# Second attention: maxima at an even pace in two turned rows, one context value product a head, low parts moved to GpSimd

## The chip, the cores and the metric

The kernel runs as one program on one core of a Trainium2 chip. The metric is the device time of one execution in microseconds. TensorE does the matrix products, VectorE, ScalarE and GpSimd the elementwise work, SyncE issues most DMAs. TensorE writes its results into eight banks of PSUM, each 128 rows by 512 floats.

## What is computed

Two attention layers, each followed by an MLP, on 4 batches. Layer 0 attends from 512 tokens to 64 context rows. Layer 1, whose attention the change touches, takes the tokens as queries; its keys and values come from the 64 context rows and the tokens themselves, with 16 heads of 32 columns:

```
B, P, K, H, NH = (4, 512, 64, 512, 16)
h = jnp.concatenate([x, latents], axis=1)
q = (latents @ q_w + q_b).reshape(b, k_len, NH, DH)
kv = (h @ kv_w + kv_b).reshape(b, p + k_len, NH, DH, 2)
attn = jnp.einsum('bkhd,bnhd->bhkn', q, kmat) / DH
attn = jnp.where(full_mask[:, None, None, :], attn, -jnp.inf)
attn = jax.nn.softmax(attn.astype(jnp.float32), axis=-1).astype(q.dtype)
attn_out = jnp.einsum('bhkn,bnhd->bkhd', attn, v).reshape(b, k_len, H)
attn_out = attn_out @ out_w + out_b + residual
```

(In the call `x` is the context and `latents` the 512 tokens.) All in float32. The kernel gets the precision of float32 from a fast format by splitting each operand into a high part and a low part (the value minus its high part) and adding up three products of them, for values and probabilities in one stacked product.

## The kernel before, in words

The stages follow one another: attention 0, MLP 0, attention 1, MLP 1. In attention 1 (about 751 to 1385 us of the span) three batches run in a loop and the last is written out after it. A batch has 4 groups of 4 heads (`c` from 0 to 3), and a group 20 steps (`STEPS`, line 67): per head `j` five key tiles `t`, of which 0 to 3 hold 128 tokens each and tile 4 (`TT`) the 64 context rows. In a step `i` of group `c`, with running number `n = 20 c + i`:

- TensorE makes the scores of the tile (L2064), keys down, 512 queries across, into bank 4 or 5, when the exponential of step n - 2 is done.
- ScalarE takes the exponential twice: L1156 writes it rounded, as high part, into slot n % 5 of `ph`, and L1157 writes it full into `pf`.
- The low part `pl = pf - ph` is made by VectorE (`split_lo`, L1331) or by GpSimd (L894). `lo_by_pool` decides: GpSimd has tiles 1 and 3, and the context tile of every second head.
- Four steps later (`LAG`) TensorE adds the tile to the head's output with two products, one by `ph` (L2079) and one by `pl` (L2080). The stationary operand holds the head's values, high and low side by side, and a column of ones. On the context tile both have 64 rows.
- After a head's last tile ScalarE copies the bank (`o_out`, L1162), VectorE adds the low half (`o_sum`, L1602), and SyncE moves the row of sums away.

The softmax needs the largest score of each query first. `max_step` makes the scores of the next group the other way, queries down (L2042, and four narrow products on the context tile, L2046), into bank 2 or 3, and VectorE reduces them (L1570, L1573). Two banks alternate, so product m waits for the reduction of m - 2. `max_items` sets the place: the 20 of the next group in steps 2 to 15, one or two a step. `max_join` (L1579) takes the minimum of token and context part (they are stored negated), `max_turn` (L2053) turns the 128 x 16 result in step 17, `max_turned` (L1586) copies it into `nT`, and SyncE (`max_row`, L565) writes it as one row into the query operand `QS`, where the scores subtract it. The scores of the next group wait for that DMA (`maxed`).

Between this work `fillers` places the projections of later groups: Q and K in parts of two or three products (L2029) and the context keys KC in one piece; group 1 also turns the tokens of the next batch (`nT0` to `nT3`, L2006; `nC`, L2010). Each result goes to bank 0 or 1, alternating, and the order of `results` says which one must be free: ScalarE takes the high part, VectorE the low part, then the bank is free. Q and K parts go to memory and come back stacked (`parts`, `stack`), two groups ahead.

After group 3 comes the tail: the value projections `nV0` to `nV4` of the next batch (L2025), the inverse sums (`B0` to `B3`, L2099, L2102), scaling and splitting on VectorE and ScalarE, and the output projection (L2088). In the last batch there are none of the next batch's projections; there GpSimd also splits eight MLP weight blocks, one every five steps from group 2 on (DMA L760/L764, L749, L753), and in group 3 of every batch adds the bias to four residual tiles (L907). The engines run their instructions in the order written; the waits are on semaphores.

## Time and profile before

| | us |
|---|---|
| median of 3 runs | 1783.35 (1782.95 to 1785.82) |
| profiled execution, its own time | 1778.49 |
| its span, first to last instruction | 1776.7 |
| TensorE busy | 1605.4 |
| VectorE busy | 1003.3 |
| ScalarE busy | 688.9 |
| GpSimd busy | 544.1 |

How to read it: PE is TensorE (PEld its loads of the stationary operand), DVE VectorE, ACT ScalarE, POOL GpSimd; L2064 is line 2064 of the kernel. In the views of waits a row says which instruction stood idle until which other ended. In the busy time by stretch a row has the stretch and its length, then busy us and count of PE, PEld, DVE, ACT and POOL, then TensorE's granted clock as a share of 2.4 GHz, the DMA share and GB/s. In shapes such as 128*65 128x512 the first pair is rows and columns of the stationary operand, the second the moving one. A product's duration includes its way through the array, so the time between two starts is what it costs.

### The profile page before, as it was taken

To read this page: it belongs to the slowest core of one execution; us is meant where nothing else is said; L and a number is where in the kernel's file an instruction comes from. 1 tells how busy PE (TensorE), PEld (TensorE's weight loads), DVE (VectorE), ACT (ScalarE), POOL (GpSimd) and SP (SyncE) were. 2 spreads that over 40 slices of the span, in tenths; PEclk is the share of its full clock that TensorE was granted. 3 is DMA by queue.
4 is the path that set the end of the run, shared out by engine and by line. 5 is a ranking of instruction groups with operands and counts; after the bars stand their busy time and mean duration, and the time that the engine had idled before them with its cause. 6 is when DMAs were issued, how large, how long until landed. Compare 5 with 4: busy or idle time off the path is not lost.

```text
span 1776.7 us, 23169 instructions
## 1 busy us (share of the span) xinstructions
PE 1605.4 (90%) x7017; PEld 1202.6 (68%) x7017; DVE 1003.3 (56%) x1625; ACT 688.9 (39%) x1243; POOL 544.1 (31%) x543
## 2 busy tenths in 40 slices
PE   5778787899999999798998999899988899999998
PEld 4667676667787787566666566566653677787886
DVE  4665656564333333487857776786788574333333
ACT  3533333341111112176737755773777432111111
POOL 3231236502122231343513432342358311303000
PEclk9888998999999999898999999999897999999999
DMA  5001104500010032522312322332221510101011
...
DMA packets 60410, 126.18 MB, mean 71 GB/s; under 512 B 9989, under 2 KB 10378, under 8 KB 60322
## 3 DMA queue, kind: packets, MB, share of 16 engines
...
q8 instruction: 31, 0.51, 0.1%
q14 instruction: 57, 0.47, 0.1%
HBM read 90.25 MB, written 34.60 MB: 70 GB/s over the span
## 4 chain that ended last, share of the span: by engine, by line
PE 72%; DVE 13%; issue 7%; ACT 5%; DMA 1%; SPq 1%; POOL 1%; DVEq 0%; ACTq 0%; POOLq 0%
PE bank L2181 19%; PE bank L2193 18%; PE bank L2029 5%; DVE RA L1331 4%; PE bank L2025 3%; PE bank L2079 3%; DVE FA L1570 3%; PE bank L2064 3%; PE bank L2080 3%; PE bank L2088 3%; PE bank L2042 2%; PE bank L1827 2%; PE bank L1851 2%; PE bank L2046 2%; PE bank L1902 1%
## 5 line engine op out<-in xcount | busy, mean ns | idle before, releaser
L2193 PE MATMUL bank<-W,RA 128*128 128x512 f32 x1536 | 378.1, 397 | 6.0 <-DVE RA L1331 5.6
L2181 PE MATMUL bank<-RA,W 128*128 (+1 forms) x1536 | 374.8, 396 | 2.9 <-issue 2.4
L2193 PEld LDWEIGHTS bank<-W,RA 128*128 128x128 f32 x1536 | 286.2, 188 | 77.6 <-DVE RA L1331 10.0
L2181 PEld LDWEIGHTS bank<-RA,W 128*128 128x128 f32 x1536 | 286.9, 188 | 75.1 <-issue 6.1
L894 POOL TENSOR_TENSOR RA<-FA,RA 128x512 fp32r<-128x512 f32 (+1 forms) x160 | 216.6, 1358 | 373.0 <-ACT FA L1157 372.7
L1223 ACT ACTIVATE FA<-bank,cols 128x512 f32<-128x512 f32 x128 | 88.2, 689 | 540.8 <-PE bank L2181 540.7
L1331 DVE TENSOR_TENSOR RA<-FA,RA 128x512 fp32r<-128x512 f32 (+1 forms) x292 | 260.8, 893 | 33.2 <-ACT FA L1157 25.9
L1729 DVE CAST RA<-FA 128x512 fp32r<-128x512 f32 x128 | 62.8, 490 | 357.3 <-ACT FA L1223 357.3
L1156 ACT ACTIVATE RA<-bank 128x512 fp32r<-128x512 f32 (+1 forms) x320 | 193.3, 604 | 165.0 <-PE bank L2064 162.7
L1570 DVE TENSOR_REDUCE FA<-bank 128x1 f32<-128x512 f32 x256 | 168.9, 685 | 63.4 <-PE bank L2042 62.5
L1157 ACT ACTIVATE FA<-bank 128x512 f32<-128x512 f32 (+1 forms) x320 | 192.7, 602 | 0.0
L2064 PE MATMUL bank<-RA 98*128 98x512 f32 (+1 forms) x320 | 139.6, 438 | 9.6 <-ACT FA L1157 5.1
L2079 PE MATMUL bank<-RA 128*65 128x512 f32 (+1 forms) x320 | 138.5, 433 | 7.9 <-DVE RA L1331 4.9
L2029 PE MATMUL bank<-RA,W 128*128 128x512 f32 (+1 forms) x576 | 140.8, 361 | 1.9 <-DVE RA L1331 1.6
L1331 DVE TENSOR_TENSOR RA<-bank,RA 128x512 fp32r<-128x512 f32 (+1 forms) x124 | 83.0, 680 | 95.1 <-ACT RA L951 33.0
L2080 PE MATMUL bank<-RA 128*65 128x512 f32 (+1 forms) x320 | 132.9, 415 | 0.0
L2029 PEld LDWEIGHTS bank<-RA,W 128*128 128x128 f32 x576 | 95.0, 191 | 36.3 <-issue 12.2
L753 POOL TENSOR_TENSOR W<-raw,W 128x512 fp32r<-128x512 f32 (+1 forms) x88 | 108.3, 1231 | 7.3
L2042 PE MATMUL bank<-RA 97*128 97x512 f32 x256 | 96.6, 416 | 13.7 <-issue 6.5
L1764 DVE TENSOR_TENSOR FA<-bank,FA 128x512 f32 (+1 forms) x128 | 86.8, 690 | 38.3 <-PE bank L2193 37.7
L2064 PEld LDWEIGHTS bank<-RA 98*128 98x128 f32 (+1 forms) x320 | 59.3, 185 | 57.1 <-ACT FA L1157 32.6
L749 POOL TENSOR_SCALAR W<-raw 128x512 fp32r<-128x512 f32 (+1 forms) x88 | 57.8, 657 | 109.8 <-PE bank L2193 51.5
...
## 6 DMA issues: line engine op xcount, KB each, us to landing
...
```

The source lines that it names most:

```text
L894: pool.tensor_tensor(pl[0:m, r, :], pf[0:m, r, :], ph[0:m, r, :].bitcast(F32), ALU.subtract).then_inc(p_lo_pool, 1)
L1156: act.activation(ph[0:m, r, :], src, ACT.Exp, scale=SCALE1)
L1157: act.activation(pf[0:m, r, :], src, ACT.Exp, scale=SCALE1).then_inc(p_exp, 1)
L1331: dve.tensor_tensor(dst, src, hi.bitcast(F32), ALU.subtract).then_inc(sem_, 1)
L1570: dve.tensor_reduce(nm_main[:, TT * j + t:TT * j + t + 1], bank[2 + i % 2][:, :], AX_X, ALU.max, negate=True).then_inc(mm_free, 1)
L2029: op = pe.matmul(dst[:, 0:m], W[:, "QK".index(kind[0]), a, k, c * P:(c + 1) * P], src[:, d, k, :], start=start, stop=stop)
L2042: pe.matmul(bank[2 + i % 2][:, :], QS[0:ROWMAX, c % 2, j, t * P:(t + 1) * P], KS[0:ROWMAX, c % 2, j, 0:S], start=True, stop=True).then_inc ...
L2064: pe.matmul(bank[4 + n % 2][0:m, :], KS[0:ROWMAX + 1, c % 2, j, t * P:t * P + m], QS[0:ROWMAX + 1, c % 2, j, :], start=True, stop=True).th ...
L2079: pe.matmul(o, v, ph[0:m, n % PRING, :], start=(t == 0), stop=False)
L2080: pe.matmul(o, v, pl[0:m, n % PRING, :], start=False, stop=(t == TT)).then_inc(pv_step, 1)
L2181: op = pe.matmul(bank[FC1_BANK[i]][:, :], W[:, slot, a, k, i * P:(i + 1) * P], yT_[:, ds(b * (2 * KT * S) + (d * KT + k) * S, S)], start=( ...
L2193: op = pe.matmul(bank[4 + t][:, :], gs[:, a, i, t * P:(t + 1) * P], W[:, slot + 1, d, i, :], start=(i == 0 and a == 0 and d == 0), stop=(i ...
```

## The change

- `lo_by_pool`: GpSimd makes the low parts of tiles 0 to 3 of every head, VectorE those of the context tile. A group has 16 and 4 in place of 10 and 10.
- Context tile: its low part goes into rows 64 to 127 of `ph` (`lo_place`), its values stand doubled in rows 64 to 127 of `VP` (one more ScalarE copy and one more VectorE subtraction for `V4`), and one product over 128 rows replaces the two over 64.
- Maxima: one a step. A group's first 13 run in steps 7 to 19 of the group before (`SHIFT = 7`), its last 7 in steps 0 to 6 of its own. Each pair of heads is joined, turned and written as a row by itself: heads 0 and 1 in step 17 of the group before, heads 2 and 3 in step 7 of their own; the scores of head 2 wait for the second row. In the last batch, group 2 makes its own last 7 and then all 20 of group 3, two a step, turned in steps 12 and 17. Ahead of the loop 13 maxima are made in place of 20.
- Projections: Q in steps 0 to 5, K in 8 to 13, KC in two parts in 14 and 15; in group 1 Q in 0 to 2, K in 3 to 5, KC in 8, the turned tokens in 9, 11, 13, 15 and 18.

```
+SHIFT = 7
...
-def max_items(i):
-    return range(max(i - 2, 0) * 10 // 7, min(max(i - 1, 0) * 10 // 7, NSTEP)) if i < 16 else range(0)
+def max_items(c, i, last):
+    if last and c == G - 1:
+        return []
+    if i < SHIFT:
+        return [(c, NSTEP - SHIFT + i)]
+    if last and c == G - 2:
+        return [(c + 1, 2 * (i - SHIFT) + m) for m in range(2)] if i < TURN else []
+    return [(c + 1, i - SHIFT)]
+
+def max_turns(c, last):
+    if last and c == G - 1:
+        return {}
+    if last and c == G - 2:
+        return {SHIFT: (c, 1), (SHIFT + TURN) // 2: (c + 1, 0), TURN: (c + 1, 1)}
+    return {SHIFT: (c, 1), TURN: (c + 1, 0)}
...
-    spans = ((1, 5), (6, 5), (11, 1)) if turns else ((1, 6), (7, 5), (12, 1))
+    spans = ((0, 3), (3, 3), (8, 1)) if turns else ((0, 6), (8, 6), (14, 2))
...
-        plan += [(s0, 1, f"nT{k}") for k, s0 in enumerate((12, 13, 15, 18))] + [(19, 1, "nC")]
+        plan += [(s0, 1, f"nT{k}") for k, s0 in enumerate((9, 11, 13, 15))] + [(18, 1, "nC")]
...
-    return t in (1, 3) or (t == TT and j % 2 == 0)
+    return t < TT
...
+        def lo_place(n):
+            return ph[C:P, n % PRING, :] if STEPS[n % NSTEP][1] == TT else pl[:, n % PRING, :]
...
+                        if SHIFT in turned:
+                            turned_row(SHIFT)
                         if ahead:
                             wait_apart(sp, (pb_free, at(0, b, USES, use1(f"{pre}Q{nc_}", last) + 1)))
                             parts(0, nb, nc_)
                         sums(HG * c)
+                        if (SHIFT + TURN) // 2 in turned:
+                            turned_row((SHIFT + TURN) // 2)
                         if ahead:
                             pair(0, (0,))
+                        sums(HG * c + 1)
+                        if ahead:
                             wait_apart(sp, (pb_free, at(0, b, USES, use1(f"{pre}KC{nc_}", last) + 1)))
                             parts(1, nb, nc_)
-                        sums(HG * c + 1)
...
+                        if TURN in turned:
+                            turned_row(TURN)
...
+                        if t == TT:
+                            act.activation(VP[C:P, t, :, 0:HD], src, ACT.Copy)
...
+                        if t == TT:
+                            dve.tensor_tensor(VP[C:P, t, :, HD:2 * HD], values_, hi_.bitcast(F32), ALU.subtract)
...
-                        if i == 0:
-                            wait_apart(pe, (maxed[c % 2], at(0, b, 32, 16 * (c // 2 + 1))))
+                        if t == 0 and j % 2 == 0:
+                            wait_apart(pe, (maxed[c % 2][j // 2], at(0, b, 32, 16 * (c // 2 + 1))))
...
-                        pe.matmul(o, v, ph[0:m, n % PRING, :], start=(t == 0), stop=False)
-                        pe.matmul(o, v, pl[0:m, n % PRING, :], start=False, stop=(t == TT)).then_inc(pv_step, 1)
+                        op = pe.matmul(o, v, ph[:, n % PRING, :], start=(t == 0), stop=(t == TT))
+                        if t < TT:
+                            op = pe.matmul(o, v, pl[:, n % PRING, :], start=False, stop=False)
+                        op.then_inc(pv_step, 1)
```

How the instructions stand, at three places. VectorE, a head's share of group 2 in the loop, before: L1331 is a low part, L1570 and L1573 are maxima, L1602 is a head's sum.

```order
L1570 TENSOR_REDUCE FA<-bank2 128x1
L1568 REGISTER_ALU
L1570 TENSOR_REDUCE FA<-bank3 128x1
L1331 TENSOR_TENSOR RA<-FA,RA 128x512
L1568 REGISTER_ALU
L1570 TENSOR_REDUCE FA<-bank2 128x1
L1568 REGISTER_ALU
L1570 TENSOR_REDUCE FA<-bank3 128x1
L1568 REGISTER_ALU
L1573 TENSOR_REDUCE FA<-bank2 128x4
L1601 REGISTER_ALU
L1602 TENSOR_TENSOR FA<-bank7,FA 32x512
```

The same engine after, with the lines of the changed kernel (L1372 low part, L1613 and L1616 maxima, L1646 head's sum):

```order
L1372 TENSOR_TENSOR RA<-FA,RA 64x512
L1645 REGISTER_ALU
L1646 TENSOR_TENSOR FA<-bank6,FA 32x512
L1611 REGISTER_ALU
L1616 TENSOR_REDUCE FA<-bank2 128x4
L1611 REGISTER_ALU
L1613 TENSOR_REDUCE FA<-bank3 128x1
L1611 REGISTER_ALU
L1613 TENSOR_REDUCE FA<-bank2 128x1
L1611 REGISTER_ALU
L1613 TENSOR_REDUCE FA<-bank3 128x1
```

The low parts of tiles 0 to 3 are gone from this queue, one maximum stands in each step, and the context low part (64 rows) and the head's sum stand behind one another ahead of the next four maxima.

TensorE, group 1 in the loop, before, from the first transpose of tokens (L2006) to the second: one step with its scores (L2064), two maxima (L2042) and two value products.

```order
L2006 MATMUL bank0<-ident,FA 128x128 x4
L2064 MATMUL bank5<-RA 128x512
L2040 REGISTER_ALU
L2042 MATMUL bank3<-RA 128x512
L2040 REGISTER_ALU
L2042 MATMUL bank2<-RA 128x512
L2079 MATMUL bank7<-RA 65x512
L2080 MATMUL bank7<-RA 65x512
L1992 REGISTER_ALU
L2006 MATMUL bank1<-ident,FA 128x128 x4
```

After, the two steps that end in the third transpose (L2054), from the maximum of the first on; the second transpose, into bank 1, stands two rows above the piece. L2113 is scores, L2090 a maximum, L2127 and L2129 value products.

```order
L2088 REGISTER_ALU
L2090 MATMUL bank3<-RA 128x512
L2122 REGISTER_ALU
L2127 MATMUL bank7<-RA 65x512
L2129 MATMUL bank7<-RA 65x512
L2113 MATMUL bank5<-RA 128x512
L2088 REGISTER_ALU
L2090 MATMUL bank2<-RA 128x512
L2124 REGISTER_ALU
L2127 MATMUL bank7<-RA 65x512
L2040 REGISTER_ALU
L2054 MATMUL bank0<-ident,FA 128x128 x4
```

A step has one maximum, the transposes are two steps apart, and the context tile (the lone L2127) has a single value product.

GpSimd, group 3 of the last batch, before: an MLP weight block (L764, L749, L753) among low parts (L894) and a residual addition (L907).

```order
L894 TENSOR_TENSOR RA<-FA,RA 128x512
L907 TENSOR_TENSOR FA<-FA,brow 128x512
L894 TENSOR_TENSOR RA<-FA,RA 128x512
L764 DMA raw<-in_L_xattn_mlp_w_dram 128x512
L749 TENSOR_SCALAR W<-raw 128x512
L753 TENSOR_TENSOR W<-raw,W 128x512
L894 TENSOR_TENSOR RA<-FA,RA 128x512
```

After, with L933 the low part and L946 the residual addition:

```order
L933 TENSOR_TENSOR RA<-FA,RA 128x512 x2
L946 TENSOR_TENSOR FA<-FA,brow 128x512
L933 TENSOR_TENSOR RA<-FA,RA 128x512 x2
L803 DMA raw<-in_L_xattn_mlp_w_dram 128x512
L788 TENSOR_SCALAR W<-raw 128x512
L792 TENSOR_TENSOR W<-raw,W 128x512
L933 TENSOR_TENSOR RA<-FA,RA 128x512 x2
```

There are four low parts a head between the same other work, where there were two or three.

## Rows read from the trace of the kernel before

**Rows 1.** The page, part 1: engine, busy us, share of the span, instructions.
```profile
PE 1605.4 (90%) x7017; PEld 1202.6 (68%) x7017; DVE 1003.3 (56%) x1625; ACT 688.9 (39%) x1243; POOL 544.1 (31%) x543
```

**Rows 2.** Busy time by stretch: third batch's groups and tail, last batch's end.
```profile
1080.59:1111.86 31.27, 27.26 (x122) 17.77 (x120) 24.98 (x37) 22.50 (x45) 12.78 (x10) 1.00 0.27 96
1111.86:1148.78 36.92, 32.64 (x150) 22.11 (x150) 27.21 (x42) 25.99 (x52) 13.91 (x11) 0.95 0.25 76
1148.78:1179.98 31.20, 29.04 (x129) 18.86 (x129) 26.57 (x41) 24.23 (x49) 12.95 (x11) 1.00 0.39 124
1179.98:1210.02 30.04, 28.14 (x127) 18.61 (x127) 25.10 (x39) 22.85 (x46) 17.36 (x13) 1.00 0.29 93
1210.02:1244.62 34.60, 33.04 (x134) 22.67 (x134) 18.67 (x25) 8.76 (x15) 3.79 (x3) 1.00 0.20 61
1310.10:1378.90 68.80, 56.77 (x167) 27.36 (x167) 56.50 (x74) 48.68 (x93) 55.27 (x49) 0.80 0.21 65
```

**Rows 3.** TensorE's waits in the third batch: releaser, total us, times, longest.
```profile
PE bank L2046 <- DVE FA L1570: 5.2, 7, 0.9
...
PE bank L2006 <- DVE FA L1560: 2.5, 2, 1.3
...
PE bank L2042 <- DVE FA L1570: 1.1, 1, 1.1
...
PE bank L2064 <- DMA RA<-rows_: 0.9, 2, 0.5
...
PE bank L2042 <- DMA RA<-k_parts: 0.5, 1, 0.5
```

**Rows 4.** Timeline of TensorE, one wait: start us, us, line, shapes, idle before.
```profile
928.63 0.40 PE L2042 MATMUL bank<-RA 97*128 97x512 f32 x1
929.68 0.63 PE L2046 MATMUL bank<-RA 97*128 97x64 f32 x4 [0.65 <-DVE FA L1570]
```

**Rows 5.** Timeline of TensorE: ordinary value products, then a context pair.
```profile
926.08 0.40 PE L2079 MATMUL bank<-RA 128*65 128x512 f32 x1
...
926.55 0.62 PE L2029 MATMUL bank<-RA,W 128*128 128x512 f32 x2
...
930.24 0.44 PE L2079 MATMUL bank<-RA 64*65 64x512 f32 x1
...
930.52 0.39 PE L2080 MATMUL bank<-RA 64*65 64x512 f32 x1
...
930.85 0.49 PE L2029 MATMUL bank<-RA,W 128*128 128x512 f32 x1
```

**Rows 6.** Timeline of ScalarE, two exponentials back to back.
```profile
1045.27 0.62 ACT L1157 ACTIVATE FA<-bank 128x512 f32<-128x512 f32 x1
1045.74 0.63 ACT L1156 ACTIVATE RA<-bank 128x512 fp32r<-128x512 f32 x1
```

**Rows 7.** Single lines: count, duration ns min/median/max, first and last start.
```profile
L894 POOL TENSOR_TENSOR RA<-FA,RA x160: 1262/1287/1822, 754.4 to 1371.7; 128x512 fp32r<-128x512 f32 x128, 64x512 fp32r<-64x512 f32 x32
...
L1331 DVE TENSOR_TENSOR RA<-FA,RA x292: 424/693/1826, 33.7 to 1766.7; 128x512 fp32r<-128x512 f32 x128, 64x512 fp32r<-64x512 f32 x16, 128x256 fp32r<-128x256 f32 x2
...
L1331 DVE TENSOR_TENSOR RA<-bank,RA x124: 425/692/693, 18.4 to 1477.9; 128x512 fp32r<-128x512 f32 x116, 128x256 fp32r<-128x256 f32 x4, 64x512 fp32r<-64x512 f32 x4
...
L1579 DVE TENSOR_TENSOR FA<-FA x16: 175/176/1204, 746.4 to 1336.2; 128x16 f32<-128x16 f32 x16
...
L907 POOL TENSOR_TENSOR FA<-FA,brow x16: 1274/1726/1744, 856.2 to 1369.4; 128x512 f32<-128x512 f32 x16
```

**Rows 8.** Timeline of TensorE: the turned row; the output product in the tail.
```profile
1044.67 0.28 PE L2053 MATMUL bank<-ident,FA 128*16 128x128 f32 x1
...
1069.31 0.93 PE L2088 MATMUL bank<-W,RA 128*128 128x512 f32 x3 [0.61 <-DVE RA L1331]
```

**Rows 9.** TensorE's waits in the last batch, 1244.62 to 1378.9.
```profile
PE bank L2046 <- DVE FA L1570: 6.7, 6, 1.9
```

**Rows 10.** Timeline of GpSimd in the last batch, first MLP weights.
```profile
1315.51 0.62 POOL L749 TENSOR_SCALAR W<-raw 128x512 fp32r<-128x512 f32 x1 [3.32 <-DMA raw<-in_L_xattn_mlp_w_dram]
```

111 lines of the change are left out of this document (61 added, 50 removed).

## The prediction

> **What bounds the kernel now.** I read the page's first two sections, then the busy time by stretches, then what TensorE waited for, then the timeline around one such wait, and last the rows of the instructions that change. TensorE is the busiest engine by far [rows 1]. The change touches the second attention alone: its three looped batches (some 164 us each, from the first score product of one to that of the next), the last batch, written out after the loop, and the few products ahead of them. The stretches [rows 2] cut the third batch into its four groups of heads and its tail: 31.3, 36.9, 31.2, 30.0 and 34.6 us. In the groups TensorE is busy for 27.3 to 32.6 us, VectorE for 25 to 27, ScalarE for 22 to 26, GpSimd for 13 to 17. So TensorE is the bound, and VectorE stands close behind and makes it wait: TensorE's waits in this batch [rows 3] are led by the maxima (6.3 us in 8 waits). Group 1 is long because transposes of the next tokens wait for a bank that VectorE frees late (2.5 us).
>
> A wait costs more than its idle column: the end of a product is modelled. The product of a maximum that waited starts 1.05 us after the one before it [rows 4], where an ordinary start follows after 0.23. So 0.82 us are lost and 0.65 are shown: I add 0.17 to each wait.
>
> **Part 1, the single context product.** A head's context tile now has two value products over 64 rows. They take from 930.24 to 930.85, 0.61 us [rows 5], while an ordinary pair over 128 rows takes 0.47 (926.08 to 926.55). They become one product over 128 rows, high part above, low part below. Its price has no row; it lies between 0.23 (an ordinary product) and 0.33 (the dearer of the two of today). I take 0.25, since the change of shape goes with the 64 rows: 16 x 0.36 = 5.8 us a batch, all on TensorE. What the rows show of 64 rows (0.28 and 0.33 between starts instead of 0.23) fits a rule: the Trainium skill, TensorEngine Tiling (Array Packing), Key Properties, says that a change of tiling mode drains the engine. By the rule 0.25 holds; without it the saving would be 16 x 0.23 = 3.7.
>
> The doubled values of the context tile cost one more ScalarE copy (0.48 to the next start [rows 6]) and one more VectorE subtraction (0.69 [rows 7]) a batch, in the tail. Nothing covers them: the output product starts late by 0.61 because of just this VectorE subtraction [rows 8]. +1.1 us a batch.
>
> **Part 2, even maxima.** Today 20 maxima of a group stand in steps 2 to 15, one or two a step, and VectorE reduces each of them beside its low parts; two banks hold them, so TensorE waits. Spread at one a step over 20 steps, and with fewer low parts on VectorE, these waits go: 6.3 + 8 x 0.17 = 7.7 us. The transposes of group 1 now stand two steps apart, in place of one after the other: 2.5 + 2 x 0.17 = 2.8 us. The maxima begin at step 7, long after their stacked rows land: 0.5 + 0.17 = 0.7 us. In steps 16 to 19 no projection runs, and a step there is paced by ScalarE's two exponentials, 0.97 us [rows 6], against 0.24 + 0.47 of TensorE; a maximum of 0.23 fits into that slack. 16 such steps a batch make at most 3.7 us; ScalarE also has head sums to move there, so I take 2.0.
>
> What comes in: the row of maxima is turned twice. One more transpose is 0.28 us [rows 8], with the score product behind it up to 0.47: 4 x 0.47 = 1.9 us a batch. The row is needed three steps after its transpose at step 17 as now, and today that wait is 0.9 us in two times [rows 3]; the same now stands at steps 7 to 10. Between 0 and 0.7 us each, I take 4 x 0.3 = 1.2. On SyncE the first row is moved ahead of the parts of Q, whose stacks are needed much later; the second stands behind the parts of K, one issue, which is inside that 0.7.
>
> **Part 3, who makes the low parts.** VectorE made 10 in a group, GpSimd 10; now GpSimd makes 16 and VectorE the four of the context tiles. GpSimd takes 1.287 us in the median (1.262 to 1.822), VectorE 0.69 from a bank but up to 1.826 with both inputs in SBUF [rows 7]: they get in each other's way. GpSimd: 16 x 1.29 = 20.6 us in groups of about 28, in group 3 also four residual additions of 1.73 [rows 7], 27.5 in all. It fits, with a lag of four steps (4 us and more) between the exponential and its product. VectorE: from 25 to 27 us of a group six low parts go, at 0.69 to 1.8 each, 1.0 as a middle; two more turned rows come; about 20 to 21 stay, in 28. But its queue gets a bunch at every fifth step: the context low part, which first waits for its exponential and often for GpSimd to end, then the head's sum; the next maximum stands behind both, and TensorE two maxima later. The joins too have both inputs in SBUF (175 ns, once 1204 [rows 7]), with TensorE's transpose behind them. New waits: between nothing and all 7.7 us back; I take 2.0.
>
> Sum for a looped batch: -5.8 - 7.7 - 2.8 - 0.7 - 2.0 + 1.1 + 1.9 + 1.2 + 2.0 = -12.8 us; three of them -38.4.
>
> **The last batch.** Groups 0 and 1 win 8 x 0.36 = 2.9 and nearly all of this batch's maxima waits, 6.7 + 6 x 0.17 = 7.7 [rows 9], and pay about 2.6 for rows and new waits: -8. Groups 2 and 3 go another way: GpSimd also splits MLP weights and is working for 55.3 us of the 68.8 from group 2 to the last value product [rows 2], and it idles 3.3 us for the first weights [rows 10]. It gets 12 more low parts, 32 for 20, at the 1.26 of an undisturbed one [rows 7]: 55.3 + 15.1 + 3.3 = 73.7, less about 2.5 since fewer of VectorE's operations stretch it, and 1 us of value products behind: 72.2 against 68.8. +3.5 us, between 0 and +12 (at 1.5 a low part). Here the new bound is GpSimd. Last batch: -4.5.
>
> Ahead of the loop seven of 20 maxima go: 7 x 0.23 = 1.6 and a wait or two, -2.
>
> **Total:** -38.4 - 4.5 - 2 = -44.9 us. The profiled execution has a span of 1776.7 and a time of 1778.5; the median of the runs is 1783.35. I take the sum off the median: 1738.
>
> **Rivals.** (a) The port gives it back. The rows show VectorE's two-input operations [rows 7] held up by GpSimd for up to 1.1 us, never those from a bank. GpSimd will be at work for three quarters of a group instead of two fifths, so each context low part and join meets it, and the maxima behind them wait. If the maxima waits return whole: 3 x (7.7 - 2.0) + 7 = +24, 1762. For it: VectorE is still at work for three quarters of the group, in order, with two banks. Against it: the maxima come at one a step, so 1.7 us of delay is under the two steps of slack. The Trainium skill says the same of the mechanism (SBUF - State Buffer, Who interferes with whom): a VectorE instruction with two SBUF inputs and a GpSimd instruction that reads SBUF block one another for the whole instruction; it speaks against giving GpSimd the work, and by it case (a) holds if all 16 context parts are late.
> (b) Hardly a new wait: without the 1.2 and 2.0 in each batch, the 3.5 of GpSimd and 3 more at the start: -44.9 - 9.6 - 6.5 = -61, 1722. For it: every group has slack on all engines but TensorE.
> (c) Slower: GpSimd becomes the bound in every group. Its low part would have to take 1.9 us in the mean: groups of 30.4, 31, 30.4 and 37.4 (16 x 1.9, in group 3 with 4 x 1.75), +1 for each looped batch in all; the end of the last batch 32 x 1.9 + 29.5 of other work (55.3 - 20 x 1.29) + 3.3 + 1 = 94.6 for 68.8, and -6 in its first half and ahead of the loop: 3 + 26 - 6 = +23, 1806. It decides from about 1.75 us on. Against it: the longest of 160 is 1.82, the median 1.29.
> (d) The change does not act: the products are bound by something that I don't see, such as ScalarE's pace (20 x 0.97 + 4 x 0.48 + about 1.7 = 23 us a group; it would have to be 31). 1783.
>
> **How the numbers follow.** Chances: forecast 0.51 (its own range 1727 to 1750), (a) 0.20, (b) 0.20, (c) 0.05, (d) 0.03, the rest 0.01. The ends: at the low one (b) with the whole 3.7 in place of 2.0, 1716; at the high one (a) with 3 more of GpSimd, 1766. A measurement of this kernel can tell 0.2%, 3.6 us, from no change: faster 0.92, same 0.03, slower 0.05.
>
> **What would show it.** Right: in a looped batch the waits of TensorE for the maxima fall under 2 us; the groups come to 27 to 31 us, group 1 loses most; one context product a head at about 0.25; GpSimd's low part under 1.4 in the mean; the stretch from group 2 of the last batch on is not shorter, with TensorE waiting for GpSimd there; the tail is 0.5 to 1 us longer. Wrong: TensorE's waits for the maxima or for the low parts are as large as before (a, c); GpSimd's mean is over 1.6 (c); scores waiting for the turned row over 1 us a time.

## The result, and the profile of the changed kernel

| | before | changed |
|---|---|---|
| median time, us | 1781.8 (9 runs, 1777.9 to 1785.8) | 1771.7 (9 runs, 1768.2 to 1778.6) |
| ratio to before, 95% interval | | 0.995 (0.993 to 0.997) |
| profiled execution: time, span, us | 1778.5, 1776.7 | 1768.3, 1766.5 |
| looped batches, first score product to the next batch's, us | 165.1, 164.1, 164.0 | 156.9, 159.3, 160.8 |
| last batch, first to last score product, us | 127.2 | 138.0 |

The kernel became 0.5% faster, by 10 us, where I had forecast 45 us and a range that ends at 1766. Twenty-two of the missing 35 us are in the three looped batches, fifteen in the last batch; the start of the kernel was three better than forecast. The forecast was taken off an earlier median of before (1783.35); off the 1781.8 of these runs it would be 1737.

The first lines are page part 1 (engine, busy us, share of the span, instructions), then the busy time by stretch that answers to [rows 2]: the third batch's four groups and tail, and the last batch from group 2 to the last value product. Columns: stretch and length, busy us of TensorE, its weight loads, VectorE, ScalarE and GpSimd, then the granted clock of TensorE, the DMA share and GB/s.

```profile
PE 1580.4 (89%) x6969; PEld 1207.2 (68%) x6969; DVE 930.5 (53%) x1565; ACT 692.6 (39%) x1247; POOL 650.4 (37%) x639
...
1062.49:1093.84 31.35, 25.17 (x121) 17.82 (x119) 19.80 (x33) 23.57 (x46) 20.48 (x16) 1.00 0.27 96
1093.84:1126.41 32.57, 30.76 (x147) 21.86 (x147) 22.52 (x39) 25.28 (x51) 20.25 (x16) 0.95 0.29 87
1126.41:1156.76 30.35, 26.57 (x127) 18.96 (x127) 21.27 (x36) 24.95 (x49) 20.87 (x17) 0.99 0.40 127
1156.76:1185.78 29.02, 27.04 (x123) 19.35 (x124) 19.73 (x34) 21.93 (x43) 22.83 (x18) 0.95 0.25 76
1185.78:1223.27 37.49, 34.43 (x135) 23.91 (x133) 20.31 (x28) 9.51 (x16) 2.77 (x3) 0.95 0.22 72
1284.91:1368.28 83.37, 67.26 (x177) 34.98 (x178) 51.80 (x73) 48.54 (x92) 65.86 (x60) 0.65 0.18 54
```

Group 1 lost 4.3 us as forecast and VectorE fell from 27.2 to 22.5 us in it, and TensorE lost some 2 us of busy time in group 0 and group 2. But the groups did not shrink by what TensorE has less to do, the tail grew from 34.6 to 37.5, and the end of the last batch from 68.8 to 83.4. Look at the granted clock too: the same group 1 took 31.01 us at 1.00 in the second batch (935.81 to 966.82) and 32.57 at 0.95 here, with the same instructions. So a stretch in which the clock fell to its lower level (1.2 instead of 2.4 GHz) for part of the time costs 1.6 us on top of the wait that stands ahead of it.

TensorE's waits in the third batch, which answer to [rows 3] (what waited, releaser, total us, times, longest):

```profile
PE bank L2113 <- DMA RA<-rows_: 5.6, 3, 3.2
PE bank L2101 <- DVE FA L1623: 3.9, 4, 1.2
PE bank L2138 <- DVE RA L1372: 1.9, 1, 1.9
PE bank L2090 <- DVE FA L1613: 1.5, 1, 1.5
...
PE bank L2090 <- DVE FA L1616: 0.6, 1, 0.6
```

The maxima waits went from 6.3 us to 2.1, about as forecast. In their place stand three others: scores that wait for the turned row (0.9 before), the transpose that waits for the join (none shown before), and the output product in the tail (0.6 before, [rows 8]). Maxima and join together are 6.0 us, hardly less than the maxima were before.

One wait for the row, at the end of the second batch's group 0 (2.9 us; the longest in the third batch is 3.2), first on SyncE (DMA issues: start, us, tile), then on TensorE (idle before and releaser in brackets):

```profile
931.88 0.35 SPq L575 DMA_DIRECT2D k_parts<-FA  x1
932.41 0.73 SPq L594 DMA_DIRECT2D RA<-rows_  x1
```

```profile
931.33 0.41 PE L2090 MATMUL bank<-RA 97*128 97x512 f32 x1
931.57 0.39 PE L2127 MATMUL bank<-RA 128*65 128x512 f32 x1
931.80 0.40 PE L2113 MATMUL bank<-RA 98*64 98x512 f32 x1
...
932.51 0.40 PE L2129 MATMUL bank<-RA 128*65 128x512 f32 x1
935.81 0.47 PE L2113 MATMUL bank<-RA 98*128 98x512 f32 x1 [2.91 <-DMA RA<-rows_]
```

The parts of K are 576 KB, the turned row is 4 KB and is issued half a microsecond behind them. The score product that needs the row starts 3.4 us after its issue, when the parts are through. The order of the two is that of the kernel before. What the change moved is the distance: there the parts left 2.8 us ahead of the row (SyncE at the same place of the third batch), since KC was projected in step 12 and not in 14 and 15.

```profile
1107.20 0.34 SPq L546 DMA_DIRECT2D k_parts<-FA  x1
...
1109.96 0.57 SPq L565 DMA_DIRECT2D RA<-rows_  x1
```

The same lines of TensorE show that the single context product costs what I took: the product at 931.57 is a head's context product, and the next starts 0.23 us later.

Last, single lines of the second attention (count, duration min/median/max in ns) and the wait of the last batch from group 2 on:

```profile
L933 POOL TENSOR_TENSOR RA<-FA,RA x256: 1255/1290/1727, 748.8 to 1361.8; 128x512 fp32r<-128x512 f32 x128
...
L1623 DVE TENSOR_TENSOR FA<-FA x32: 166/599/1208, 738.0 to 1322.2; 128x8 f32<-128x8 f32 x32
```

```profile
PE bank L2127 <- POOL RA L933: 12.7, 8, 4.6
```

GpSimd's low part kept its 1.29 us; the join of the maxima went from 0.176 to 0.599 us in the median, and TensorE waits 12.7 us for GpSimd in the last two groups.

### The profile page after: what moved, and what is told of

Its sections match the earlier page's. It is cut to its first block, busy times and chain, and to the rows that moved or that the text cites. A ratio compares the mean times of both kernels' runs of the same rounds, so it can differ in the third digit from the quotient of the medians.

```text
span 1766.5 us, 23408 instructions
## 1 busy us (share of the span) xinstructions
PE 1580.4 (89%) x6969; PEld 1207.2 (68%) x6969; DVE 930.5 (53%) x1565; ACT 692.6 (39%) x1247; POOL 650.4 (37%) x639
## 4 chain that ended last, share of the span: by engine, by line
PE 69%; DVE 12%; issue 8%; ACT 6%; DMA 2%; POOL 2%; DVEq 0%; ACTq 0%; SPq 0%; POOLq 0%
PE bank L2231 19%; PE bank L2243 18%; PE bank L2077 6%; DVE RA L1372 3%; PE bank L2113 3%; PE bank L2138 3%; PE bank L2090 3%; PE bank L2073 2%; PE bank L2127 2%; PE bank L1875 2%; PE bank L2129 2%; PE bank L1899 2%; DMA RA<-rows_ 2%; PE bank L1950 1%; POOL RA L933 1%
## 5 line engine op out<-in xcount | busy, mean ns | idle before, releaser
L933 POOL TENSOR_TENSOR RA<-FA,RA 128x512 fp32r<-128x512 f32 x256 | 330.0, 1302 | 255.3 <-ACT FA L1198 253.1
L2243 PEld LDWEIGHTS bank<-W,RA 128*128 128x128 f32 x1536 | 286.3, 188 | 78.4 <-DVE RA L1372 11.3
L2231 PEld LDWEIGHTS bank<-RA,W 128*128 128x128 f32 x1536 | 287.0, 188 | 75.1 <-issue 6.2
L1613 DVE TENSOR_REDUCE FA<-bank 128x1 f32<-128x512 f32 x256 | 175.0, 688 | 135.0 <-PE bank L2090 130.1
L2113 PE MATMUL bank<-RA 98*128 98x512 f32 (+1 forms) x320 | 143.2, 447 | 26.0 <-DMA RA<-rows_ 21.0
L1372 DVE TENSOR_TENSOR RA<-FA,RA 128x512 fp32r<-128x512 f32 (+2 forms) x196 | 151.1, 771 | 12.6 <-ACT FA L1198 4.2
L2127 PE MATMUL bank<-RA 128*65 128x512 f32 x320 | 136.7, 427 | 13.0 <-POOL RA L933 12.7
L1372 DVE TENSOR_TENSOR RA<-bank,RA 128x512 fp32r<-128x512 f32 (+1 forms) x124 | 82.8, 680 | 84.2 <-ACT RA L990 32.8
L2077 PEld LDWEIGHTS bank<-RA,W 128*128 128x128 f32 x576 | 99.5, 195 | 37.1 <-DVE FA L1598 7.2
L2090 PE MATMUL bank<-RA 97*128 97x512 f32 x256 | 105.2, 419 | 14.6 <-issue 7.5
L2129 PE MATMUL bank<-RA 128*65 128x512 f32 x256 | 107.3, 419 | 0.0
L2113 PEld LDWEIGHTS bank<-RA 98*128 98x128 f32 (+1 forms) x320 | 60.7, 190 | 63.3 <-issue 34.6
```

The lines of the kernel that those rows point to most:

```text
L933: pool.tensor_tensor(lo_place(n), pf[0:m, r, :], ph[0:m, r, :].bitcast(F32), ALU.subtract).then_inc(p_lo_pool, 1)
L1372: dve.tensor_tensor(dst, src, hi.bitcast(F32), ALU.subtract).then_inc(sem_, 1)
L1613: dve.tensor_reduce(nm_main[:, TT * j + t:TT * j + t + 1], bank[2 + i % 2][:, :], AX_X, ALU.max, negate=True).then_inc(mm_free, 1)
L2077: op = pe.matmul(dst[:, 0:m], W[:, "QK".index(kind[0]), a, k, c * P:(c + 1) * P], src[:, d, k, :], start=start, stop=stop)
L2090: pe.matmul(bank[2 + i % 2][:, :], QS[0:ROWMAX, c % 2, j, t * P:(t + 1) * P], KS[0:ROWMAX, c % 2, j, 0:S], start=True, stop=True).then_inc ...
L2113: pe.matmul(bank[4 + n % 2][0:m, :], KS[0:ROWMAX + 1, c % 2, j, t * P:t * P + m], QS[0:ROWMAX + 1, c % 2, j, :], start=True, stop=True).th ...
```

## The experiments

Three suspicions stood after this: the order on SyncE, GpSimd's share at the end of the last batch, and the doubled values in the tail. A fourth, the join, came from the waits. Then the parts of the change themselves were to be priced. All medians are of runs on the same chip as runs of before (1780 to 1783 us in these); so a difference between the medians of two versions is good to some 3 us. Intervals are 95%. Stretches and waits are those of one profiled run of each version.

### The three suspected costs, one at a time

**The turned row ahead of the parts of K.**

```diff
                         sums(HG * c + 1)
+                        if TURN in turned:
+                            turned_row(TURN)
                         if ahead:
                             ...
                             parts(1, nb, nc_)
-                        if TURN in turned:
-                            turned_row(TURN)
```

> The changed kernel with one edit: on SyncE the turned row of step 17 is issued ahead of the K parts (576 KB) and not behind them. Theory Q (queue): the 4 KB row, issued 0.5 us behind the K parts, lands only when that transfer is through (3.2 us and not 1.8), and TensorE stands 2.9 us at the start of a group, in 11 groups. With the row first the wait falls to 0.8 us or less, step 19 of a group from 4.0 to 2 us, the whole by 11 x 2.3 = 25 us to about 1746, 0.980 of before. Theory J (join): the row is late because its join and transpose are late behind VectorE; then the wait stays above 2 us and the time within 5 us of 1771.

Measured: 1757.9 us, ratio 0.986 (0.984 to 0.988), 14 us less than the changed kernel. The waits for the row fell to between 2.6 and 3.1 us a batch (in all from 21.0 to 10.9), the batches to 153.3, 157.1 and 159.1. The order matters, and two lines moved on one queue win more than the whole change did. It brought less than I expected: a row is late in two or three places a batch and not in every group, and five of the fifteen stretches of the loop (four groups and a tail, three times) are still at 0.91 to 0.95.

**GpSimd's share in groups 2 and 3 of the last batch** (10 low parts a group instead of 16):

```diff
-def lo_by_pool(i):
+def lo_by_pool(i, last=False):
     j, t = STEPS[i % NSTEP]
+    if last and i >= 2 * NSTEP:
+        return t in (1, 3) or (t == 2 and j % 2 == 0)
     return t < TT
```

> The changed kernel with one edit: in groups 2 and 3 of the last batch GpSimd makes 10 low parts a group (tiles 1 and 3, tile 2 of every second head), VectorE the other 10. Theory G (GpSimd is the bound there): groups 2 and 3 come back from 76 us to 62 to 66, the whole falls by 10 to 14 us to about 1760, 0.987 of before. Rival C: these groups are long because two maxima a step and a halved clock make TensorE the bound; then they stay over 72 us and the time is within 4 us of 1771.

Measured: 1768.3 us (1756.3 to 1769.2), ratio 0.990 (0.986 to 0.994). In the profiled run groups 2 and 3 took 33.7 and 32.7 us instead of 39.7 and 36.6, 10.0 us less; the median moved by only 3.4. In the profiled run the rest was lost where the edit changes nothing: the first score product of the second attention starts at 750.7 us for 746.3, and from the last one to the end are 412.3 us for 405.2 (405.6 in the version below that has this edit and two more).

**The doubled context values made late**, by one VectorE copy behind the work of the tail; the first context value product of a batch waits for it:

```diff
-                        if t == TT:
-                            act.activation(VP[C:P, t, :, 0:HD], src, ACT.Copy)
...
-                        if t == TT:
-                            dve.tensor_tensor(VP[C:P, t, :, HD:2 * HD], values_, hi_.bitcast(F32), ALU.subtract)
...
+                def double_values(nb, b, last=False, first=False):
+                    dve.wait_ge(pb_free, at(0, b, USES, use1(f"nV{TT}", last, first) + 1))
+                    dve.tensor_copy(VP[C:P, TT, :, 0:2 * HD], VP[0:C, TT, :, 0:2 * HD]).then_inc(v_double, 1)
```

> The changed kernel with one edit: the second half of the doubled context values is made by one VectorE copy at the end of the tail, off the way of the output products, instead of a ScalarE copy and a VectorE subtraction ahead of them. Theory: the two operations make TensorE wait 1.9 us for VectorE in the tail, and the output products behind that wait run at a lower granted clock: the step and tail fall from 36 to 38 us to 34.6 to 35, the wait to 0.6, and the time by 3 x 2.3 = 7 to 1764. Rival: only the 1.1 us of the two operations come back, 1768, and the copy's own wait at the first context tile of the batch can eat that.

Measured: 1769.1 us (1767.2 to 1772.1), ratio 0.993 (0.991 to 0.996): 2.6 us less than the changed kernel, hardly more than can be told. Yet the tail did what was expected, in all three batches:

```profile
1032.18:1066.88 34.70, 32.97 (x135) 1.00 0.25 78
```

(the row is the second batch's tail; the columns here and below, where not said otherwise: busy us of TensorE alone, then granted clock, DMA share, GB/s). The tail fell by 2.8 us in the second and third batch, but the three batches together took 478.0 us for 477.0. Group 3 became longer: TensorE waits for the join there, and its clock is at 0.89 to 0.94 where the changed kernel had 1.00 in two of three. What was won in the tail was lost in waits a group away.

### All three together

> The changed kernel with three edits: the row ahead of the K parts; the share of the last batch as in the run on it; and the context values are doubled by one VectorE copy in the gap behind the last low part of the tail, in place of the ScalarE copy and the VectorE subtraction ahead of the output projection. Theory: the three causes add up, 25 + 12 + 3 x (1.9 of wait and 1.5 of halved clock in the output product) = 47 us below 1771.7: 1725, 0.968 of before. If they hide behind one another, it is above 1740.

Measured: 1736.2 us (1732.6 to 1738.2), ratio 0.974 (0.972 to 0.976). The third batch and the end of the last:

```profile
1054.54:1084.18 29.64, 25.20 (x120) 1.00 0.25 90
1084.18:1115.16 30.98, 29.16 (x147) 1.00 0.28 84
1115.16:1144.31 29.15, 26.55 (x126) 1.00 0.40 133
1144.31:1172.57 28.26, 25.78 (x123) 1.00 0.32 98
1172.57:1207.24 34.67, 32.91 (x134) 1.00 0.25 77
1263.33:1335.88 72.55, 58.83 (x176) 0.76 0.23 70
```

The looped batches take 151.8, 152.9 and 152.7 us, the last 121.6: together 41 us less than before, where the sum of the forecast has 43. And the fifteen stretches of the loop (four groups and a tail, three times) are all at a granted 1.00, where six of the changed kernel's are at 0.95, and three of the kernel before (0.87, 0.95 and 0.95, each a group 1). Alone the three edits gave 13.8, 3.4 and 2.6 us, together 35.5: 15.7 us belong to none of them. That figure is loose: by means in place of medians it is 12, and with four runs an edit I estimate its uncertainty at 10 us.

**Each undone again.** If those 15.7 us are stretches at the lower clock that begin where waits lie close together, each edit must cost more undone than it gave alone. Undone here: the row behind the parts of K again, and all full tiles of the last two groups to GpSimd again (the diffs above, backwards).

> The version at 1736 with one of its three edits undone: the second turned row stands behind the parts of K again on SyncE's queue. The three edits alone gave 13.8, 3.4 and 2.6 us, together 35.5, so 15.7 are theirs only in company. Theory: one late row costs itself and the stretch at the lower granted level behind it, and a stretch begins only where waits lie close together; so undoing the row costs more here than the 13.8 it gave alone, 18 to 28 us: looped batches of 158 to 161 us, 1755 to 1764. Rival: the row's price is its wait alone, 1.6 us in four places a batch: 22 less what is hidden, 1750 or less, with no group below a granted 1.00.

Measured: 1756.6 us (1752.4 to 1758.2), ratio 0.984 (0.983 to 0.986): +20.3 us for one DMA's place in a queue (18 if each version is set against its own runs of before), against 13.8 when it alone was mended. The two are not clear of one another. The last looped batch, groups 0 to 2:

```profile
1061.78:1094.30 32.52, 26.74 (x120) 0.93 0.25 92
1094.30:1127.96 33.66, 31.85 (x146) 0.91 0.28 84
1127.96:1159.15 31.19, 26.54 (x126) 1.00 0.39 123
```

Group 1 has the same instructions in both: 29.2 us busy at 1.00, 31.9 at 0.91. In the rival's account no group would have fallen below 1.00; here four of the fifteen stretches did. That the late row brings such stretches is what these two traces show; how it does is open.

> The version at 1736 with another of its three edits undone: GpSimd makes all low parts of full tiles in the last two groups of the last batch too. Theory: GpSimd is the bound there and nowhere else, so these two groups take 75 to 77 us instead of 65.6, the looped batches stay at 152 to 153, and the time is 1745 to 1748. Rival: as when that edit was made alone, only 3.4 us of it reach the end, since what follows has slack: 1739 to 1741.

Measured: 1747.6 us (1745.4 to 1748.5), ratio 0.980 (0.978 to 0.981): +11.3 us (9 against its own runs of before), against 3.4 when it alone was mended. The looped batches stay at 153.0, 152.7 and 153.7 us. The two groups took 74.6 us for 65.6, so this cost is the size that the traces showed (10.0 us in the two groups), and the 3.4 was the exception; the single edit's runs spread from 1756 to 1769, and one of its four shows the whole gain. So undoing the edits one by one does not prove that each is worth more in company.

### The parts of the change, one at a time

**The single context product alone**, on the kernel before, with GpSimd's 10 low parts on full tiles only:

```diff
 def lo_by_pool(i):
     j, t = STEPS[i % NSTEP]
-    return t in (1, 3) or (t == TT and j % 2 == 0)
+    return t in (1, 3) or (t == 2 and j % 2 == 0)
...
-                        pe.matmul(o, v, ph[0:m, n % PRING, :], start=(t == 0), stop=False)
-                        pe.matmul(o, v, pl[0:m, n % PRING, :], start=False, stop=(t == TT)).then_inc(pv_step, 1)
+                        op = pe.matmul(o, v, ph[:, n % PRING, :], start=(t == 0), stop=(t == TT))
+                        if t < TT:
+                            op = pe.matmul(o, v, pl[:, n % PRING, :], start=False, stop=False)
+                        op.then_inc(pv_step, 1)
```

> The kernel before with the single context product alone; of the low parts GpSimd keeps 10 a group (tiles 1 and 3, tile 2 of every second head), the maxima and projections stand as before. If the product costs about 0.25 and the pair 0.61 on TensorE's path: 3 x (5.8 - 1.1) + 2.9 = 17 us less, 1765, 0.990 of before. If TensorE's time in the groups is set by its waits for VectorE, the saved 0.36 us turns into longer waits and it is within 4 us of before; the tail 1 to 2 us longer in each looped batch either way.

Measured: 1783.2 us (1779.9 to 1787.0), ratio 1.001 (1.000 to 1.003): nothing. The last looped batch, groups 1 to 3 and tail (all five engines as above):

```profile
1114.95:1151.71 36.76, 31.01 (x145) 22.03 (x146) 27.76 (x42) 25.95 (x52) 13.31 (x11) 0.94 0.24 77
1151.71:1184.21 32.50, 29.83 (x127) 20.21 (x126) 26.37 (x42) 24.99 (x50) 12.93 (x10) 0.91 0.38 119
1184.21:1212.74 28.53, 26.52 (x123) 18.19 (x123) 24.13 (x39) 22.08 (x44) 15.67 (x13) 1.00 0.30 97
1212.74:1248.52 35.78, 32.90 (x132) 22.55 (x133) 20.11 (x27) 9.59 (x16) 4.28 (x3) 1.00 0.19 59
```

Against [rows 2], group 3 is 1.5 us shorter, but group 2 is 1.3 longer at a granted 0.91, and the tail 1.2 longer, where the doubled values stand. TensorE has less to do and waits for the same VectorE: its waits for the maxima and the join came to 5.2 and 2.7 us in this batch.

**Without the even maxima**, but with the single product and GpSimd's full share (the diff above, and):

```diff
-    return t in (1, 3) or (t == TT and j % 2 == 0)
+    return t < TT
```

> The kernel before with the single context product and with all low parts of full tiles made by GpSimd, but with the maxima where they were, one or two a step in steps 2 to 15, and one row. Theory: the crowding of the maxima is what cancels the 16 x 0.36 us of the single product (as in the run with the small share, 1783), and VectorE's relief takes only part of it away: waits for maxima of 3 to 6 us a batch stay, looped batches of 161 to 163 us, and the last batch pays GpSimd's wait: 1773 to 1783. Rival: VectorE's load was the whole cause: the waits for maxima go, looped batches of 155 to 158 us and 1760 to 1768, about the changed kernel or better, and even maxima bring nothing.

Measured: 1769.6 us (1766.3 to 1775.8), ratio 0.993 (0.991 to 0.996). That is the changed kernel's time: as they were put in, with their second row behind the parts of K, the even maxima brought nothing that these runs can tell. What moved the kernel was VectorE's relief (1783.2 without it).

**The share undone in the changed kernel** (10 and 10 in every group):

```diff
-    return t < TT
+    return t in (1, 3) or (t == 2 and j % 2 == 0)
```

> The changed kernel with one part undone: GpSimd makes 10 low parts of a group as before (tiles 1 and 3, and tile 2 of every other head), VectorE the other 10; even maxima, two rows and the single context product stay. Theory: the even maxima do the work in the loop and the larger share of GpSimd only adds its own wait in groups 2 and 3 of the last batch. So the looped batches stay at 157 to 161 us, the last two groups fall from 76.3 to about 66 us as when the share was cut there alone, and the time is 1762 to 1770. Rival: VectorE's queue is what held the maxima, and with 10 low parts a group it holds them again: TensorE waits over 5 us a batch for maxima and joins, looped batches of 161 to 164 us, 1775 to 1785.

Measured: 1794.5 us (1786.6 to 1796.7), ratio 1.006 (1.003 to 1.008): 23 us more than the changed kernel and slower than before. The rival was right, and beyond its own range. The last two groups of the last batch did fall, to 65.1 us, but the looped batches took 167.1, 170.2 and 171.5. TensorE's waits in the last of them, and its group 1:

```profile
PE bank L2101 <- DVE FA L1623: 5.8, 6, 1.3
PE bank L2113 <- DMA RA<-rows_: 4.9, 2, 2.5
```

```profile
1119.80:1155.78 35.98, 32.93 (x147) 23.35 (x147) 27.08 (x45) 25.08 (x50) 13.98 (x10) 0.88 0.24 79
```

VectorE has 4.6 us more to do in this group than in the changed kernel, TensorE's busy time grew by 2.2 at a clock of 0.88, and 14 of 15 stretches of the loop are below 1.00.

**The same three, undone in the version with the three edits**, where nothing hides them: the share (10 and 10 everywhere), the single product (two products over 64 rows again, no doubled values), and the even maxima (the schedule of before).

> The version with the row first and the late copy, with the low parts of every group shared 10 and 10 as before the change (the version at 1736 had that share only in the last two groups of the last batch). Theory: the row behind the parts of K is not what made the share needed; VectorE with 10 low parts of up to 1.8 us a group is late at the joins and the projections' splits, TensorE waits over 8 us a batch for VectorE and runs some stretches at the lower level: looped batches of 156 to 162 us instead of 152.5, 1750 to 1765. Rival: the share only covered the late row; with the row early it is worth nothing: 1733 to 1740.

> The version at 1736 (row first, smaller share in the last two groups) with one part undone: the context tile of a head has two value products over 64 rows again, and no doubled values. Theory: with no long wait left TensorE is the bound in every group, so the 16 x 0.36 us of the sum come back whole: 5.8 us a looped batch, about 23 in all, 1755 to 1762. Rival: the gain is taken up by slack of TensorE against ScalarE and VectorE at every fifth step, as in the run that had the single product alone and gained nothing: 1736 to 1745.

> The kernel before with the single context product, the late copy and the new share (10 and 10 in the last two groups of the last batch), but with the maxima in steps 2 to 15, one row and the old places of the transposes: the version at 1736 with its even maxima undone. By the steps of the run without even maxima: groups of 28.5, 35.8, 29.7 and 28.5 and a tail of 34.7, 157 us a looped batch instead of 152.5, and 1 to 3 us in the last batch: 1750 to 1758. So the even maxima are worth 15 to 20 us where their second row is early, and lose it where it is late. Rival: the sum's terms hold, 7.7 + 2.8 + 0.7 + 2.0 less 1.9 and 1.2, some 10 us a batch: 1770 to 1776.

| undone | time, us | ratio to before | against 1736.2 | looped batches, us |
|---|---|---|---|---|
| larger share of GpSimd | 1759.9 (1756.4 to 1764.4) | 0.989 (0.986 to 0.992) | +23.6 | 158.4, 160.4, 160.0 |
| single context product | 1755.3 (1752.4 to 1758.4) | 0.985 (0.982 to 0.988) | +19.1 | 155.1, 155.3, 157.0 |
| even maxima, two rows | 1754.6 (1751.3 to 1763.0) | 0.986 (0.982 to 0.990) | +18.4 | 160.1, 157.3, 156.7 |

All three came where the theories put them. They sum to 61 us where the whole is 45: with one of them missing the others are worth less. Of the 16.7 us that the looped batches grew without the even maxima, 12.6 are in the three groups 1, where the transposes of tokens stand one after the other again (35.8, 35.0 and 34.7 us for 31.0). The pair of context products, from the version that has it again:

```profile
1126.58 0.39 PE L2089 MATMUL bank<-RA 97*128 97x512 f32 x1
1126.90 0.44 PE L2127 MATMUL bank<-RA 64*65 64x512 f32 x1
1127.18 0.39 PE L2128 MATMUL bank<-RA 64*65 64x512 f32 x1
1127.51 0.72 PE L2076 MATMUL bank<-RA,W 128*128 128x512 f32 x2
```

From the maximum ahead of it to the product behind it are 0.93 us, with the single product 0.47 (931.33 to 931.80 in the changed kernel, rows above): 0.46 a head, 7.4 a batch. In the profiled run the looped batches grew by 3.3, 2.3 and 4.3 of it, and the last by 7.4.

### The join, and a better version

**A step of slack at the joins**, on the version with the three edits: the maxima one step earlier, TensorE's transposes where they were.

```diff
-SHIFT = 7
+SHIFT = 6
+BACK = 7
...
-                            if i + 1 in turns:
+                            if i + 2 in turns:
```

> The version with the row first, the smaller share in the end of the last batch and the late copy (1736), and with the maxima one step earlier, so that the two joins stand in VectorE's queue one step ahead of where they stood while TensorE turns the row in the same step as before. Theory: the join is late because it stands behind a low part that waits and runs against GpSimd; with a step (1.4 us) of slack TensorE's wait for it, 4.4 us a batch in 5 times, falls under 1 us, the row waits stay at 2 to 3 us, and no product behind a wait is slow: 3 to 4 us less a batch, 1722 to 1728. Rival: VectorE is late as a whole, not the join alone: the wait comes back at the maxima or at the row's copy, and the time stays within 3 us of 1736.

Measured: 1736.5 us (1732.6 to 1740.3), ratio 0.974 (0.972 to 0.977): nothing gained, as the rival said, though the wait for the join is gone, 4.4 us in 5 times before it. The join itself takes 168 ns in the median here, for 600. Its waits in the last looped batch, then groups 1 and 2 of it:

```profile
PE bank L2120 <- DMA RA<-rows_: 3.1, 3, 1.5
PE bank L2097 <- DVE FA L1621: 1.4, 1, 1.4
```

```profile
1081.12:1113.74 32.62, 30.85 (x146) 0.95 0.27 84
1113.74:1142.61 28.87, 26.48 (x126) 1.00 0.41 134
```

The row is waited for longer, 9.7 us in the three batches for 6.9, new waits of TensorE for other instructions of VectorE stand beside it, and five of the fifteen stretches are below 1.00 again, each group 1 among them. I take the row for the cause, since the steps ahead of it became shorter; the next run bears on that.

**Everything one step earlier**, so that the row has a step more until the next group:

```diff
-TURN = 17
-SHIFT = 6
-BACK = 7
+TURN = 16
+SHIFT = 5
+BACK = 6
...
-    spans = ((0, 3), (3, 3), (8, 1)) if turns else ((0, 6), (8, 6), (14, 2))
+    spans = ((0, 3), (3, 2), (7, 1)) if turns else ((0, 5), (8, 5), (13, 2))
...
-        plan += [(s0, 1, f"nT{k}") for k, s0 in enumerate((9, 11, 13, 15))] + [(18, 1, "nC")]
+        plan += [(s0, 1, f"nT{k}") for k, s0 in enumerate((8, 10, 12, 14))] + [(18, 1, "nC")]
```

> The version with slack at the joins (1736), with maxima, turned rows and projections all one step earlier, so that the turned row has one step of 1.4 us more until the first score product of the next group. Theory: what the slack at the joins won was lost again at the row (step 19 and the two after it: 2.4 to 3.7 us), partly as stretches at the lower granted level; with the row a step earlier these waits go, no group runs below 1.00 in the loop, and the groups come to 27 to 29 and 31: 148 to 150 us a looped batch, 1718 to 1728. Rival: the stacked rows or the parts of K are now late instead, or VectorE is: 1732 or more.

Measured: 1724.0 us (1721.6 to 1728.1), ratio 0.968 (0.966 to 0.971). The last looped batch's groups:

```profile
1047.78:1075.39 27.61, 25.37 (x120) 1.00 0.28 89
1075.39:1108.62 33.23, 31.03 (x146) 0.95 0.27 84
1108.62:1136.60 27.98, 27.16 (x126) 1.00 0.42 138
1136.60:1162.41 25.81, 25.45 (x120) 1.00 0.34 107
```

Three groups lost 1 to 2.5 us against the version at 1736; group 1 became 2.3 us longer, with one step of 3.7 us where a projection's bank is freed late. The waits for the row fell from 9.7 to 0.8 us in the three batches. So with more room for the row the kernel gained 12.5 us (10 if each is set against its own runs of before), though this edit moved the projections too. The step of 3.7 us and the start of the last batch's group 2 were tried last.

**GpSimd's first weight loads three steps earlier**, and then also **the transposes of group 1 spread**:

```diff
                     load(srcs, u, before)
+                    if L.index == 1 and g == 0 and u == 0:
+                        yield
...
-                        if last and n >= 2 * NSTEP and n % 5 == 0:
+                        if last and (n == 2 * NSTEP - 3 or n >= 2 * NSTEP and n % 5 == 0):
```

> The version one step earlier (1724) with one edit: GpSimd issues the loads of the first two blocks of MLP weights three steps ahead of where it splits the first, instead of right ahead of it. Theory: GpSimd stands idle for 4.1 us there, with four low parts queued behind, and TensorE waits 3 us for them and runs on at the lower granted level: the step of 3.8 us in the third group of the last batch falls to 1.5, the two last groups from 64.2 to 60 or 61 us, the time to 1720 or 1721. Rival: the wait for the weights only moves behind, since the blocks that follow are loaded one at a time: 1723 to 1725.

```diff
-    spans = ((0, 3), (3, 2), (7, 1)) if turns else ((0, 5), (8, 5), (13, 2))
+    spans = ((0, 3), (3, 2), (8, 1)) if turns else ((0, 5), (8, 5), (13, 2))
...
-        plan += [(s0, 1, f"nT{k}") for k, s0 in enumerate((8, 10, 12, 14))] + [(18, 1, "nC")]
+        plan += [(s0, 1, f"nT{k}") for k, s0 in enumerate((9, 11, 13, 17))] + [(18, 1, "nC")]
```

> The version one step earlier with the weights early, and in the second group of each looped batch the last product of K one step later and the four transposes of the next tokens in steps 9, 11, 13 and 17. Theory: the step of 3.7 us there is a product that waits for a bank which VectorE frees late because the turned row stands between; with a step between them it falls to 2.5, and the group from 33.2 us at a granted 0.95 to 31 at 1.00: 6 us less than the run with the weights early alone, 1713 to 1717. Rival: the work of TensorE in that group is the bound and the wait only moves: within 2 us of that run.

Measured: 1726.5 us (1725.9 to 1727.3), ratio 0.968 (0.967 to 0.970), and 1723.1 us (1721.7 to 1727.0), ratio 0.966 (0.964 to 0.968). Neither brought the time that its theory said; the intervals of all three versions overlap. For the weights I had taken the wrong releaser. GpSimd, then TensorE, at the start of group 2 in the run with the weights early:

```profile
1251.10 0.59 POOL L804 DMA_DIRECT2D raw<-in_L_xattn_mlp_w_dram  x1
...
1252.24 1.30 POOL L940 TENSOR_TENSOR RA<-FA,RA 128x512 fp32r<-128x512 f32 x1
1257.54 0.62 POOL L793 TENSOR_SCALAR W<-raw 128x512 fp32r<-128x512 f32 x1 [3.99 <-DMA raw<-in_L_xattn_mlp_w_dram]
```

```profile
1260.66 1.19 PE L2099 MATMUL bank<-RA 97*128 97x512 f32 x2 [2.50 <-DMA RA<-k_parts]
```

Three steps in the program are one low part on GpSimd, since the other two are not its own, so the load was issued 1.2 us earlier against the start of the group and no more, and it landed 6.4 us after its issue for 3.9 without the edit; and what TensorE waits for in that step is the stacked rows of the K parts, 2.5 us here and 2.1 without the edit, not GpSimd. In the other, the step of 3.7 us fell to 1.4, and group 1 came down as its theory said, from 31.1, 34.4 and 33.2 us to 30.8, 32.0 and 30.8. But group 0 is at 0.94 in the second and third batch, where it was at 1.00, and takes 1.5 to 1.7 us more, and the last batch's group 2 takes 2.4 more; what sets the clock there is open.

## Why the prediction was wrong

**The total can be reached, but not by the terms of the sum.** The version with three small edits lands at 1736.2 us, 2 from the forecast, with looped batches of 151.8 to 152.9 us where the forecast's would be 151.2 to 152.3. In part that is luck. TensorE still waits 5.5 to 6.5 us a batch there for maxima and joins, where the sum left 2.0, and 1.5 to 2.9 for rows. What makes up for it is a context pair that cost 0.46 a head and not 0.36 (1.6 us a batch), no group 1 below a granted 1.00 (1.6), and the doubled values off TensorE's way (1.1).

**Step that failed first: the second row on SyncE.** I wrote that it stands behind the parts of K, "one issue, which is inside that 0.7". The issue is 0.35 us; the 576 KB that it sends are not, and the change itself brought them up close to the row: 0.5 us ahead of it, for 2.8 in the kernel before, where the same order cost 0.5. The row's wait in the third batch was 5.6 us in three times where I had 2.1 in all (the 0.9 of before and 1.2 new), and the version with the three edits loses 20.3 us when only this is undone. Of my signs of being wrong this one came: scores that wait for a row over 1 us a time. I had counted the queue in instructions and not in bytes. The Trainium skill says it (DMA: Bandwidth & Descriptors, Queues, rings and completion order): on each DMA engine the descriptors of one queue are consumed in ring order. The trace agrees: from the issue of the row to the product that waits for it are 3.4 us behind the parts (932.41 to 935.81) and 2.5 ahead of them (1081.68 to 1084.18 in the version with the three edits).

**Second: the last batch, +3.5 with an upper end of +12.** From group 2 on it took 83.4 us for 68.8, +14.6. GpSimd's work was as summed (65.9 us; 55.3 + 15.1 less 2.5 is 67.9). The step that failed is the one from work to time: I let GpSimd's total be the bound and added one idle of 3.3 us, where it idled for 13.5 us before ([rows 2]) and for 17.5 after. But TensorE does not wait once at the end: four low parts stand behind the first weights (4.6 us, the first of eight waits that make 12.7), and between the waits it runs at a granted 0.65 instead of 0.80. The share there is worth 9 to 11 us in the good version.

**Third: the joins.** The sum took 2.0 us a batch for all new waits behind VectorE. The joins alone make TensorE wait 3.9 us a batch, so that with the maxima it waits 6.0 us in the third batch, for 6.3 before. I had a join of 175 ns, once 1204 [rows 7]; it is 599 in the median.

**The doubled values, +1.1 in the tail.** The mechanism and the place were right. The tail is 34.7 us without the two operations and 36.0 with them at a granted 1.00 (867.2 to 903.2 in the changed kernel), +1.3; but two of the three tails fell to 0.95 and took 37.5. Alone, mending it gave 2.6 us.

**Under all of them: the clock was held constant.** No term stood for TensorE's clock. Six stretches of the loop are at 0.95, where the kernel before has three below 1.00, and one costs some 1.6 us. The Trainium skill describes a clock that comes down again and again where TensorE waits for a DMA between pieces of work (TensorE: Matmul & The Clock Gate, HAM oscillation), in a kernel far from its peak. The trace agrees in part: here the clock falls in a kernel that is 89% busy, behind waits for the row, but not behind each of them, and in the tail behind a wait for VectorE. [rows 2] already had the 0.95 and 0.80 that should have warned me.

**The terms one by one.** Maxima waits: forecast 7.7 gone and 2.0 new; with the joins 6.3 us became 6.0. The single product at 0.25: it is 0.23, the price of any product over 128 rows here. That agrees with the rule of the Trainium skill that a change of tiling mode drains the engine (TensorEngine Tiling (Array Packing), Key Properties), since no such change is left there. The pair that it replaced cost more than I read from [rows 5], since the step into the pair is slower too (0.32 us for 0.23). 19.1 us by undoing it, for 20.3 in the sum (3 x 5.8 + 2.9). Even maxima, second row and transposes: forecast 10.1 a batch, 18.4 in all by undoing them, so under half, since VectorE's relief alone takes most of the maxima waits away: 1.2 us of the 6.3 were left in the last looped batch of the run without even maxima, with 3.6 for the join. The larger share had no term of its own in the sum; it is worth 23.6, most of all. The join's wait is 4.4 us a batch in the version with three edits, yet taken away it brought nothing.

**The rivals.** (a) is nearer in size, 1762, and wrong in its cause. The waits behind VectorE came back nearly whole, at the joins; but with GpSimd's share undone they are larger (5.8 for joins, 1.7 for maxima), so the larger share does not bring them, it holds them down. Nor does it make the joins slow: they take 599 ns in the median, 627 with the share undone, and 168 where they stand a step earlier in VectorE's queue. By the rule of the Trainium skill (SBUF - State Buffer, Who interferes with whom) I had let all context parts be late; they are 792 ns in the mean, where those of before over 64 rows were 831. (c) is wrong: the low part is 1.302 us in the mean, not 1.9. (d) is wrong, the groups moved. (b), hardly a new wait, did not come either: with the row early the rows and joins still make TensorE wait 6 to 7 us a batch.

**With the failed terms at their measured size.** In the three looped batches, row waits 16.1 us for 6.3 (+9.8), waits for maxima and joins 20.1 for 6.0, with 0.17 a wait (+14.1), three more stretches below 1.00 than before, at 1.6 us (+4.8); the last batch's end 14.6 for 3.5 (+11.1); and 0.10 more won on each context pair (-5.6): -44.9 becomes -10.7, 1771 off the median of these runs. Of the rest, the first half of the last batch gained 4 less than summed and the start of the kernel 3 more. That it fits so well is luck too, since the run on the joins shows that a wait taken away need not come back as time. The distance of the K parts, GpSimd's idle time and the joins' place could have been read from the program and the trace of before; how many stretches would fall could not.
